# Two mixtures of 64 experts: quads of experts taken in pairs in TensorE's order

**Profile.** One profiled execution on the slowest core, in us unless ns is written; L12 is line 12 of the kernel. 1 busy time (PEld: TensorE's weight loads), 2 busy tenths in 40 slices (PEclk: granted clock), 3 DMA queues, 4 the chain that ended last, 5 costly groups with the idle time before them and its releaser, 6 DMA issues.

```text
span 1085.3 us, 23158 instructions
## 1 busy us (share of the span) xinstructions
PE 911.3 (84%) x7246; PEld 690.7 (64%) x7250; DVE 760.2 (70%) x2648; ACT 536.0 (49%) x1500; POOL 278.6 (26%) x373
## 2 busy tenths in 40 slices
PE   5899969999996899956898199999999999848992
PEld 4466846766765456744898066667667676636992
DVE  7856775786777866786676557787687667585675
ACT  4232043565564322033454257777687778733563
POOL 1503055222201003027754320000000000047752
PEclk9998986998997999965999589999999999957996
DMA  9222079800005304075320266435434633062413
GB/s 241 49 56 77 1 285 374 248 2 1 2 2 134 92 1 132 1 188 153 94 62 26 76 201 188 125 110 156 140 103 148 181 104 106 1 202 75 113 42 122
DMA packets 134948, 119.74 MB, mean 110 GB/s; under 512 B 10755, under 2 KB 115227, under 8 KB 134836
## 3 DMA queue, kind: packets, MB, share of 16 engines
q1 hardware_dynamic: 130292, 109.83, 34.3%
q0 software_dynamic: 4544, 8.54, 2.4%
HBM read 67.45 MB, written 51.80 MB: 110 GB/s over the span
## 4 chain that ended last, share of the span: by engine, by line
PE 62%; DVE 20%; issue 7%; DMA 4%; ACT 3%; SPq 1%; POOL 1%; DVEq 0%; POOLq 0%; ACTq 0%
PE psum L932 7%; PE psum L941 6%; PE psum L1518 6%; PE psum L1436 4%; PE psum L2024 3%; PE psum L2071 3%; PE psum L720 3%; PE psum L2525 3%; PE psum L2570 3%; PE psum L2537 2%; DVE a_L L2695 2%; PE psum L1989 2%; PE psum L722 2%; PE psum L721 2%; DVE a_G L2614 2%
## 5 line engine op out<-in xcount | busy, mean ns | idle before, releaser
L2222 DVE TENSOR_REDUCE a_negmax<-psum 128x2 f32<-128x512 f32 x128 | 84.2, 685 | 39.8 <-PE psum L2024 38.9
L2166 ACT ACTIVATE a_PT<-psum 128x1024 f32<-128x1024 f32 x64 | 65.4, 1023 | 30.0 <-PE psum L2054 29.7
L2641 ACT ACTIVATE a_pr<-a_L,a_least 128x128 f32<-128x128 f32 x128 | 50.6, 395 | 54.8 <-DVE a_least L2695 54.8
L987 ACT ACTIVATE f_hT<-psum,f_wt 128x128 f32<-128x128 f32 x156 | 44.5, 368 | 41.5 <-PE psum L932 40.5
L2643 ACT ACTIVATE a_pr<-a_L,a_least 128x256 f32<-128x256 f32 x128 | 63.3, 495 | 0.0
L987 ACT ACTIVATE g_hT<-psum,g_wt 128x128 f32<-128x128 f32 x156 | 44.4, 368 | 36.8 <-PE psum L932 36.8
L2525 PE MATMUL psum<-a_KT,a_Q 64*128 64x128 f32 (+1 forms) x512 | 60.0, 353 | 1.4 <-DVE a_least L2695 1.4
L2024 PE MATMUL psum<-a_turned 24*128 24x256 f32 x256 | 58.3, 349 | 1.9 <-DVE a_negmax L2222 1.7
L2560 PEld LDWEIGHTS psum<-a_PT,a_V 128*64 128x64 f32 x512 | 31.0, 136 | 41.0 <-issue 16.8
L2651 ACT ACTIVATE a_PT<-psum 128x384 f32<-128x384 f32 x128 | 55.5, 487 | 1.9 <-PE psum L2537 1.7
L2537 PE MATMUL psum<-ident,a_pr 128*128 128x128 f32 x384 | 53.6, 276 | 2.8 <-DVE a_pr L2461 2.5
(11 more groups left out here) (581 smaller groups left out, 2675.1 us busy)
## 6 DMA issues: line engine op xcount, KB each, us to landing
z<-a_G SPq DMA_DIRECT2D x32, 512.0 KB, 2.9
a_X<-z SPq DMA_DIRECT2D x16, 1024.0 KB, 6.8
f_slots_dram<-empty SPq DMA_DIRECT2D x1, 8910.0 KB, 26.8
g_slots_dram<-empty SPq DMA_DIRECT2D x1, 8910.0 KB, 50.7
a_X<-z SPq DMA_DIRECT2D x16, 512.0 KB, 3.9
f_wgu<-in_gate_up SPq DMA_DIRECT2D x16, 384.0 KB, 6.7
z<-pad SPq DMA_DIRECT2D x6, 1024.0 KB, 9.6
g_wgu<-in_gate_up SPq DMA_DIRECT2D x16, 384.0 KB, 6.4
```

The costliest lines, as they stand in the source:

```text
L987: act.activation(hT[:, i % 2, c, :], bank[i % 2][:, P * c:P * c + P], ACT.Relu, bias=wt[i % WBUF][:, B1 + c:B1 + c + 1]).then_inc(relu_don ...
L2166: act.activation(PT[m % 4][:, :, :, :].rearrange("p j t n -> p j (t n)"), core.psum[:, 2 + 2 * (u % 2):4 + 2 * (u % 2), :], ACT.Exp, scale ...
L2222: dve.tensor_reduce(negmax[:, :, h], bank[h % 2].rearrange("p (t n) -> p t n", n=SEQ), AX.X, ALU.max, negate=True).then_inc(max_done, 1)
```

**Starting point.**

| what | value |
|---|---|
| median of 3 runs | 1083.33 us (1082.08 to 1093.51) |
| the profiled execution's own time | 1086.98 us, span 1085.3 us |
| loop over quads, first mixture: first silu to last product of gate and up | 69.4 to 101.1 us of the span |
| the same, second mixture | 403.7 to 433.4 us |
| TensorE matmul busy, whole span | 911.3 us (84%) |
| VectorE busy | 760.2 us (70%) |
| ScalarE busy | 536.0 us (49%) |
| mean granted TensorE clock | 0.904 of full speed |

**Task.**

```python
def _moe_forward(x, router_w, w_gate, w_up, w_down, ws_gate_up, ws_down):   # T=2048 tokens, D=128
    probs = softmax(x @ router_w.T)
    topk_w, topk_ids = top_k(probs, 8)                  # E=64 experts, capacity C=64 slots each
    topk_w = topk_w / sum(topk_w)
    ...
    xb = x_buf[:E * C].reshape(E, C, -1)                # the tokens of each expert's slots
    g = einsum('ecd,edf->ecf', xb, w_gate)              # F=96
    u = einsum('ecd,edf->ecf', xb, w_up)
    h = silu(g) * u
    y = einsum('ecf,efd->ecd', h, w_down)
    ...
    return routed + (silu(sg) * su) @ ws_down           # weighted sums per token, and a shared expert

x = x + 0.5 * L0_ffn(layernorm(x));  x = x + L0_attn(layernorm(x));  x = x + 0.5 * L0_ffn(layernorm(x))
x = x + 0.5 * L1_ffn(layernorm(x));  x = x + L1_attn(layernorm(x));  x = x + 0.5 * L1_ffn(layernorm(x))
```

**Modification.** The loop goes by rounds of two quads on TensorE, ScalarE and VectorE alike. In round r TensorE makes gate and up of quads 2r and 2r+1, the turns of quads 2r-2 and 2r-1, at times a product of the shared expert, and the down products of quads 2r-4 and 2r-3. The rounding of a group of outputs on ScalarE stands one round later than its weighting, behind both silus. The four blocks of the summing matrix are made two in round 5 and two in round 7. Buffers, banks and the instructions themselves are the same.

```diff
-    SHARED_AT = (3, 6, 9, 12)
-    MADE_AT = (10, 11, 13, 14)
+    ROUNDS = QUADS // 2
+    SHARED_AT = (2, 3, 4, 6)
+    MADE_AT = (5, 5, 7, 7)
...
-        for q in range(QUADS + 2):
-            if q < QUADS:
-                gate_up(q)
-            if 1 <= q < QUADS + 1:
-                turn_hidden(q - 1)
-            if q >= 2:
-                down(q - 2)
-            if q in SHARED_AT:
-                shared_out(SHARED_AT.index(q))
+        for r in range(ROUNDS + 2):
+            if r < ROUNDS:
+                gate_up(2 * r)
+                gate_up(2 * r + 1)
+            if 1 <= r < ROUNDS + 1:
+                turn_hidden(2 * r - 2)
+                turn_hidden(2 * r - 1)
+            if r in SHARED_AT:
+                shared_out(SHARED_AT.index(r))
+            if r >= 2:
+                down(2 * r - 4)
+                down(2 * r - 3)
...
-        for q in range(QUADS):
+        def gates(q):
             act.wait_ge(gu_done, q + 1)
             if q >= 2:
                 act.wait_ge(h_ready, q - 1)
             act.activation(gate[:, q % 2, :, :], gate_up_bank(q)[:, :, 0:F0], ACT.Silu).then_inc(silu_done, 1)
-            if q < 2:
-                take_chunk(HALF + 2 + q)
-            if q >= 4 and q % 2 == 0:
-                round_outputs(q // 2 - 2)
-        round_outputs(PAIRS // WP - 2)
-        round_outputs(PAIRS // WP - 1)
+
+        for r in range(ROUNDS):
+            gates(2 * r)
+            gates(2 * r + 1)
+            if r == 0:
+                take_chunk(HALF + 2)
+                take_chunk(HALF + 3)
+            if r >= 3:
+                round_outputs(r - 3)
+        for g in range(ROUNDS - 3, ROUNDS):
+            round_outputs(g)
...
-        for q in range(QUADS + 1):
-            if q < QUADS:
-                take_hidden(q)
-            if q >= 1:
-                take_turned(q - 1)
-            if q >= 4 and q % 2 == 0:
-                take_outputs(q // 2 - 2)
-            if q - 1 in SHARED_AT:
-                shared_add(SHARED_AT.index(q - 1))
-            if q in MADE_AT:
-                dve.wait_ge(numbered, 1)
-                make_block(0, MADE_AT.index(q))
-        take_outputs(PAIRS // WP - 1)
+        for r in range(ROUNDS + 2):
+            if r < ROUNDS:
+                take_hidden(2 * r)
+                take_hidden(2 * r + 1)
+            if 1 <= r < ROUNDS + 1:
+                take_turned(2 * r - 2)
+                take_turned(2 * r - 1)
+            if r >= 2:
+                take_outputs(r - 2)
+            if r in SHARED_AT:
+                shared_add(SHARED_AT.index(r))
+            for p in range(RING):
+                if MADE_AT[p] == r:
+                    dve.wait_ge(numbered, 1)
+                    make_block(0, p)
```

**Forecast.** TensorE was taken to set the pace. Per mixture, 2.5 us from pairs and perhaps 0.5 us around shared products, less 1 to 2 us at the tail, net 1 us; 2 us off 1083.33 us gave 1081.5 us, range 1075 to 1088.

**After the run.** Change in run time: -0.75%.

Over 20 runs of each kernel the median went from 1087.7 us to 1081.14 us, 6.6 us less. The ratio of the two kernels is 0.9925, with a 95% interval from 0.9898 to 0.9953; it leaves out slow runs, those over 1.5% above the fastest of the same kernel, which are four after (1089.94 to 1092.49 us) and one before (1097.86 us). By this interval the change takes off 5 to 11 us, where 2 us were forecast. The first three runs of before alone had given the 1083.33 us that the forecast started from.

What follows compares the result with a forecast made beforehand.

Steps and rivals of the forecast that it cites:

- TensorE sets the pace through most of the loop: Where the change acts, TensorE's closely following weight loads were taken to set the pace, idling where the kind of product changes.
- the last quads are bound elsewhere: At each mixture loop's end, the last pauses removed were expected to give no gain, as something other than TensorE limits there.
- The bound of 7.4 us: TensorE's pauses ahead of turns and down products: eight of sixteen of each go, 3.7 us a mixture, at most.
- The guess of 2.5 us a mixture for the pairs: In each mixture's loop, five or six rounds of paired quads were counted as gaining from fewer TensorE pauses, 2.5 us.
- The first mis-sized term: Around the shared products in each mixture's loop, a further gain of perhaps 0.5 us.
- the first rounds gain nothing: At the loop's start, the first round can't gain: it waits for ScalarE's chunk copies and the first hidden products.
- The second mis-sized term: Tail from last gate and up to first sums: more VectorE work and down products owed, net cost 1 to 2 us.
- The rival that TensorE's clock falls at the second mixture's sums: Idle TensorE lowers its clock there for some 6 us; with no tail loss, 1089 us; no chance of its own given.

**Why the prediction was right in direction and too small in size.**

The time forecast, 1081.5 us, lies 0.4 us from the median measured, and that is luck. The forecast started from 1083.33 us, the median of three runs, where 20 runs of the same kernel gave 1087.7 us, and it took off 2 us, where the medians differ by 6.6 us.

**The main cause of the measured gain** is that TensorE changes less often between two forms of product. In this loop gate and up and the down products load 64 columns of weights, the turn (the transpose of the hidden product) loads 96 and the shared product 128. TensorE's weight loads stood idle where a 64-column product met a wider one: 0.28 us ahead of a turn, 0.18 us between a turn and the down products, 0.17 us between down products and a shared product. Behind a shared product the timeline lists no idle time, but the gate and up there cost 0.80 us in place of 0.65 us. Between down products and the next gate and up, or between a turn and a shared product, the loads followed each other without a pause wherever they waited for no other engine. The Trainium skill, in "TensorEngine Tiling (Array Packing)", section "Tiling Modes", states that a change of the tiling mode, not just of the tile, drains TensorE; the trace agrees, with 0.17 to 0.28 us idle where 64 columns and wider loads meet.

Counted by the order, a mixture before had 16 x 2 changes for its quads and 4 x 2 for the shared products, 40 in all; after it has 8 x 2 = 16, as the shared product now stands beside the turns, which are wide too. The loop went from 34.4 to 32.2 us in the second mixture and, at a clock of 1.00, from 34.8 us (a second trace of the kernel before) to 32.5 us in the first: 4.5 us in both.

**The experiments split this in two.** With only the shared product moved ahead of the down products, by quads as before, the loops took 33.8 and 33.4 us: 1.0 us gained in each, with as many groups of products as before and only their neighbours changed. With pairs of quads but the shared product behind the down products they took 33.4 and 33.0 us: 1.4 us gained. Both together gave 2.3 and 2.2 us. Later rounding on ScalarE alone gave 0.1 us. The new order on VectorE and ScalarE gives nothing by itself that shows: with TensorE alone put back to quads in the changed kernel the loops took 33.8 and 33.5 us, as with the shared product moved alone. But the new order on the feeding engines is needed: with TensorE in pairs and VectorE and ScalarE both left by quads the loops took 50.9 and 52.5 us (at clocks of 0.90 and 0.88), and the kernel 3.0% more than before. TensorE then waited for hidden products that stood behind a copy on VectorE or behind a rounding on ScalarE; which of the two orders would do alone was not tried.

**Point by point.**

- That TensorE sets the pace through most of the loop, that it loses time where the kind of product changes, and that the last quads are bound elsewhere, was right. In the second mixture before, the chain of waits ran over VectorE and ScalarE from 423.2 to 433.5 us and over TensorE ahead of that. Pauses taken out in that last part need not shorten the loop.
- The bound of 7.4 us, eight pauses of 0.46 us in each of two mixtures, counted idle time of the weight loads as if it were all time of the chain. A round without a shared product shrank from 3.18 to 2.89 us, 0.29 us and not 0.46 us: a part of that idle time lies under the products ahead, as matmuls show busy for 18 of the 18 us from 407 to 425 us before. The guess of 2.5 us a mixture for the pairs, five or six rounds, is above the 1.4 us that pairs alone gave.
- The first mis-sized term is the shared product, put at "perhaps 0.5 us" a mixture. Moved alone it gave 1.0 us. A shared product behind down products cost 1.09 us and 0.15 us more in the gate and up behind it, 1.24 us; between a turn and down products it costs 0.89 us where nothing holds it up, so that four could give 4 x 0.35 = 1.4 us. In two rounds of the second mixture it still waited 0.23 us at its weights; what it waited for there was not tried (in the order it has to wait for VectorE's addition of the shared product before it, which ended just ahead of it).
- That the first rounds gain nothing fits: in the second mixture the changed kernel came to the seventh quad's gate and up after 9.3 us of its loop and the kernel before after 10.9 us, but the changed one still owed one turn and two quads of down products more. At 0.35 us a turn and 0.59 us a quad of down products before, these are 1.5 us, about all of the lead.
- The second mis-sized term is the end, put at a net loss of 1 to 2 us. Its length was forecast well: "about 7 us" from the last gate and up to the first sum, measured 6.83 us. But before it took 4.65 us from the end of that product, not the 5.5 us from its start that the prediction set beside it. Two turns and three quads of down products more are owed there, where the prediction counted two quads of down products; at 0.57 us for two turns and 0.51 us a quad after, they make 2.1 us of the 2.18 us by which the end grew. As that work no longer stands ahead of the last gate and up, the end costs about 0.1 us net. The prediction's own figures, 7 us in place of 5.5 us and a last gate and up 2 us earlier, give no loss; its 1 to 2 us stood for VectorE arriving late, without a size of its own.
- The rival that TensorE's clock falls at the second mixture's sums came true in the trace: granted 0.79 and 0.92 in the two stretches of 6 us, where before it was 1.00. From the first to the last product of these sums it took 30.5 us in place of 28.9 us, 1.6 us more. It was not the loss that decides: in the first mixture the fall to 0.58 at the same place was gone, and its sums took 28.9 us in place of 31.7 us. Nor is the longer wait shown to be its cause: with the later rounding alone, and with the shared product moved alone, both of which keep TensorE's gate and up, turns and down products by quads, the second mixture's sums began with 6 us at 0.50, and in the repeat of the kernel before both mixtures' sums began at 1.00.

**What stays open.** The whole kernel gained 5 to 11 us by its interval, the loops 4.5 us at equal clock. The remainder, 0.6 to 6.6 us, lies outside the two loops. Stages that the change does not touch differ between the two traces by as much: the second block's first mixture took 139.5 us before (clock 0.79) and 136.0 us after (0.80), its attention 340 us (0.96) and 342 us (0.95). The kernel before, run in three batches of 20, 23 and 12 runs, had medians of 1087.7, 1084.11 and 1088.63 us, so that a batch alone moves by 4.5 us; the changed kernel was run in one batch. Whether the new order also makes a low clock rarer, or chance gave the rest, these runs don't settle.

**What to carry to other kernels.**

Count TensorE's changes between products whose weights have 64 columns and wider ones, and order independent products so that like stands beside like: in this loop a pair of changes cost 0.29 to 0.35 us on the chain. Take their price from the period of a round in the chain of waits, since the idle time of the weight loads overstates it. When TensorE's order goes to pairs, look at the order of the engines that feed it too: here all that TensorE needs next has to stand ahead of the copies and roundings that wait for its last products, as each buffer has two places.

**What had not been expected of the hardware.**

The shared product needs no pause behind a turn, although the two load 96 and 128 columns and differ in the rows they use (128 and 96): the pause hangs on 64 columns against wider ones here. And a stretch's granted clock moved between executions of one order: the first mixture's loop was granted 0.94 in one trace of the kernel before and 1.00 in the other, 36.3 against 34.8 us. Over the first 6 us of that mixture's sums it was 0.51 in the one and 1.00 in the other.
